# Attention over a graph on one core: edge tiles in two buffers, a reordered head and a tail in row blocks

### What does this kernel compute?

```python
# x: (1354, 256), adj: (1354, 1354), 8 heads of 256
q = (x @ Wq).reshape(h, n, d)      # k and v in the same way
a = einsum('hnd,hmd->hnm', q, k) * d ** -0.5 + adj + adj
mask = adj == 0.0
a = where(mask, 0, softmax(where(mask, -1e6, a)))
out = einsum('hnm,hmd->hnd', a, v).transpose(1, 0, 2).reshape(n, h * d) @ Wout
return layernorm(x + out)
```

### What was edited?

Edge tiles have two buffers instead of three, so the load that follows step i is that of tile i+2, not i+3; the order in which the adjacency is made into edges moves with it. At the start, one tile of values instead of four stands ahead of the first scores, the rest follows behind the first four steps; the first head's keys are loaded once the first part of the rows has been spilled, and its queries near the end of the spills. At the end, the last of the 88 tiles is transposed by TensorE rather than in blocks and by DMA, and the last group's projection, addition and transposition back are done in three blocks of rows, each with its statistics.

```diff
-EDGES = 3
+EDGES = 2
-V_FIRST = (0, 1, 2, 3)
-V_BEHIND = ((4, 5), (6, 7), (8,), (9, 10))
+V_FIRST = 0
+V_BEHIND = ((1, 2, 3, 4), (5, 6, 7, 8), (9,), (10,))
...
+        END = H * TILES - 1
+        END_ROWS = 3 * SQ
+        ENDS = ((0, 5, 0), (5, 10, 1), (10, 11, 2))
+        ROW_BLOCKS = ((0, P), (P, 2 * P), (2 * P, COLS[-1]))
+        BLOCK_BANK = (6, 7, 1)
...   SyncE: in the loop of the spills
+                    if n == HEAD_SPILLS:                  # 2 * DC = 4
+                        head_spilled(sp)
+                        sp.dma_start(kraw[:, :, :], kscr[:, :, 0:N]).then_inc(k_loaded, 16)
+                    if n == SPILLS - 3:
+                        sp.wait_ge(spilled[0], 16 * len(range(0, SPILLS, BUFS)))
+                        sp.dma_start(qraw[:, :, 0:N], qscr[:, :, 0:N]).then_inc(q_loaded, 16)
...   SyncE: behind it
-            store_values(0)
-            spilled_all(sp)
-            sp.dma_start(kraw[:, :, :], kscr[:, :, 0:N]).then_inc(k_loaded, 16)
-            sp.wait_ge(pads_done, 2)
-            sp.dma_start(qraw[:, :, 0:N], qscr[:, :, 0:N]).then_inc(q_loaded, 16)
-            for t in V_FIRST[1:]:
-                store_values(t)
+            store_values(V_FIRST)
...   SyncE: in the 88 steps
-                if s == TOGETHER[j] - 1:
+                if i == END - 1 or s == TOGETHER[j] - 1 and i < END:
                     sp.wait_ge(blocked, i + 1)
                     shuffle(GROUPS * h + j)
...   GpSimd and ScalarE: the first head's second half of the values one step earlier
-                if t in (4, 5):
+                if t in (4, 5) and i != 5:
                     split_v(h, t - 4)
+                if i == 4:
+                    split_v(h, 1)
...   TensorE: the end
+            def turn_end():
+                pe.wait_ge(normed, END + 1)
+                for n, (k0, k1, bank) in enumerate(ENDS):
+                    for k in range(k0, k1):
+                        rows, at = min(P, N - k * P), bank * BANK + (k - k0) * END_ROWS
+                        last = nc.tensor.transpose(ps[0:rows, at:at + END_ROWS],
+                                                   prob[END % 2][0:END_ROWS, k * P:k * P + rows],
+                                                   ident[0:END_ROWS, 0:END_ROWS])
+                    if n in (0, 2):
+                        last.then_inc(end_turned, 1)
...
+            rows_back(0)
             project(g - 2)
+            turn_end()
             attend(g - 1, 0, TILES)
-            for n in range(3):
-                rows_back(n)
+            rows_back(1)
+            rows_back(2)
             project(g - 1)
             attend(g, 0, HALVES[0][1])
             rows_back(3)
             attend(g, HALVES[1][0], TILES)
-            project(g)
-            for n in (4, 5):
-                rows_back(n)
+            project_block(0)
+            project_block(1)
+            rows_back(4)
+            project_block(2)
+            rows_back(5)
+            rows_back(6)
...   VectorE: the end
-            product_low(g)
-            add(g)
-            for n in (4, 5):
-                statistics(n)
-            finish(1, TILES - 3, TILES)
+            for b in range(3):
+                block_low(b)
+            block_add(0)
+            block_add(1)
+            statistics(4)
+            block_add(2)
+            statistics(5)
+            finish(1, TILES - 3, TILES - 2)
+            statistics(6)
+            finish(2, TILES - 2, TILES - 1)
+            finish(3, TILES - 1, TILES)
```

More of the change, by code:

```diff
@@ L188, in program, with block_y @@
         xt_nodes = ((0, EARLY_X * P), (EARLY_X * P, N))
-        PAIRS = ((0, 1), (2, 3), (4, 5), (6, 7), (8, 9), (10,))
-        PAIR_BANK = (3, 0, 1, 2, 3, 0)
-        PAIR_GROUP = (0, 1, 2, 3, 4, 4)
+        PAIRS = ((0, 1), (2, 3), (4, 5), (6, 7), (8,), (9,), (10,))
+        PAIR_BANK = (3, 3, 0, 1, 2, 3, 0)
+        END = H * TILES - 1
[3 more added lines that the diff above has]
+        BLOCK_BANK = (6, 7, 1)
+        def block_y(b):
+            n0, n1 = ROW_BLOCKS[b]
+            return ps[:, BLOCK_BANK[b] * BANK:BLOCK_BANK[b] * BANK + DC * (n1 - n0)].rearrange("p (c n) -> p c n", c=DC)
         def sem(name):
@@ L218, in program @@
         blocked = sem("blocked")
+        end_turned, end_hi, end_lo = sem("end_turned"), sem("end_hi"), sem("end_lo")
         moved = [sem(f"moved{b}") for b in range(2)]
@@ L275, in edge_buf, with head_spilled, by_blocks, end_piece @@
             return b, E_IN[b] + 16 * (i // EDGES)
+        HEAD_SPILLS = 2 * DC
+        def head_spilled(engine):
+            for b in range(BUFS):
+                engine.wait_ge(spilled[b], 16 * len(range(b, HEAD_SPILLS, BUFS)))
+        def by_blocks(g):
+            return WIDE[g % GROUPS] - (SQ if g == GROUPS * H - 1 else 0)
+        def end_piece(n):
+            k0, k1, bank = ENDS[n]
+            rows = min(P, N - k0 * P)
+            got = ps[0:rows, bank * BANK:bank * BANK + (k1 - k0) * END_ROWS].rearrange("p (k a i) -> p k a i", a=3, i=SQ)
+            hi, lo = (p[0:rows, k0:k1, 0:3 * WIDE[-1]].rearrange("p k (a w) -> p k a w", a=3)[:, :, :, 2 * SQ:3 * SQ]
+                      for p in (pt_hi_t, pt_lo_t[(GROUPS * H - 1) % 2]))
+            return got, hi, lo
         def spilled_all(engine):
@@ L353, in load_wout @@
                              ).then_inc(wo_loaded, 16)
-            values_spilled(sp, CG * 2)
-            load_values(0)
-            load_wout(0)
             def shuffle(g):
@@ L367, in shuffle @@
                 for a in range(2):
-                    w = min(WIDE[j], COLS[j] - a * WIDE[j])
+                    w = min(by_blocks(g), COLS[j] - a * WIDE[j])
                     for q in range(4):
@@ L385, in _ @@
                         store_values(n)
+                    if i == 0:
+                        values_spilled(sp, CG * 2)
+                        sp.wait_ge(pads_done, 2)
+                        load_values(0)
+                        load_wout(0)
                 if t == 7 and h < H - 1:
@@ L433, in _ @@
                 nc.gpsimd.memset(edge[n % EDGES][3 * SQ:P, :], 0.0).then_inc(edge_clear, 1)
-            spilled_all(pool)
             pool.wait_ge(edge_clear, 2)
+            pool.wait_ge(spilled[0], 16 * len(range(0, SPILLS, BUFS)))
             nc.gpsimd.memset(qraw[:, :, N:NP], 0.0).then_inc(pads_done, 1)
             pool.wait_ge(pads_done, 1)
+            pool.wait_ge(spilled[1], 16 * len(range(1, SPILLS, BUFS)))
             nc.gpsimd.memset(vraw[2 * SQ:P, TILES - 1, :], 0.0).then_inc(pads_done, 1)
@@ L483, in _ @@
             pool.wait_ge(q_ready, 2)
+            spilled_all(pool)
             nc.gpsimd.memset(pt_lo_t[0][3 * SQ:P, TILES - 1, :].bitcast(FP32), 0.0).then_inc(pt_clear, 1)
@@ L491, in shuffle_last @@
                 dst = pt_lo_t[g % 2][:, :, :].bitcast(FP32)
-                pool.wait_ge(blocked, h * TILES + 2 * j + TOGETHER[j])
+                pool.wait_ge(blocked, min(END, h * TILES + 2 * j + TOGETHER[j]))
                 pool.wait_ge(pt_clear, min(g, 1) + 1)
@@ L562, in evacuate @@
                                      ).then_inc(v_free, 1)
[L564 to L570, removed]
+            for s in range(2):
+                act.wait_ge(set_full[s], PARTS * USES)
+            for c in range(3):
+                split_k(0, c)
+                evacuate(v_pieces(V_FIRST)[c])
+            evacuate(v_pieces(V_FIRST)[3])
             act.wait_ge(consts, 3)
@@ L615, in _ @@
                 h, t = i // TILES, i % TILES
-                if t in (4, 5):
+                if t in (4, 5) and i != 5:
                     values_high(h, t - 4)
+                if i == 4:
+                    values_high(h, 1)
                 if (t == 0 or t % 2 == 1 and t >= 3) and begun(i) >= 0:
@@ L628, in _ @@
                     evacuate(n)
+                if i == END:
+                    normalise(i)
                 if t in (2, TILES - 1) and begun(i) >= 0:
@@ L632, in _ @@
                     high(begun(i + 1), 0)
-                normalise(i)
+                if i < END:
+                    normalise(i)
                 if t in (4, 6, 8) and begun(i) >= 0:
@@ L637, in _, with end_high, deviation @@
                     evacuate(n)
+            def end_high(n):
+                got, hi, _ = end_piece(n)
+                act.wait_ge(end_turned, min(n, 1) + 1)
+                act.wait_ge(pt_lo, 2 * (GROUPS * H - 1) + min(n, 1) + 1)
+                nc.scalar.activation(hi, got, ACT.Copy).then_inc(end_hi, 1)
+            def deviation(t0, t1):
+                act.wait_ge(mean_done, t1)
+                nc.scalar.activation(std[:, t0:t1], mv[:, t0:t1, 1], ACT.Sqrt, bias=eps[:, :]).then_inc(std_done, 1)
             g = GROUPS * H - 1
             high(g - 1, 1)
-            product_high(g - 1)
             high(g, 0)
             high(g, 1)
-            act.wait_ge(mean_done, TILES - 3)
-            nc.scalar.activation(std[:, 0:TILES - 3], mv[:, 0:TILES - 3, 1], ACT.Sqrt, bias=eps[:, :]
```

(84 more changed lines are left out.)

### Where does the old version spend its time?

One profiled execution on the slowest core, in us unless ns is written; L12 is line 12 of the kernel. 1 busy time (PEld: TensorE's weight loads), 2 busy tenths in 40 slices (PEclk: granted clock), 3 DMA queues, 4 the chain that ended last, 5 costly groups with the idle time before them and its releaser, 6 DMA issues.

```text
span 967.2 us, 14641 instructions
## 1 busy us (share of the span) xinstructions
PE 923.3 (95%) x5588; PEld 844.2 (87%) x5588; DVE 627.4 (65%) x822; ACT 516.6 (53%) x590; POOL 420.9 (44%) x554
## 2 busy tenths in 40 slices
PE   6999998978999999999999999999999999999975
PEld 6999986856999999999999999999999999999975
DVE  5533312125687778786778777787778777778655
ACT  4333334436566565665675666576466665675430
POOL 0001001036545854484467356545854484457220
PEclk9999999999999999999999999999999999999987
DMA  8699988675789798969888978789798969878741
GB/s 300 240 378 355 337 300 316 221 225 139 203 222 211 212 244 185 266 141 260 197 231 167 281 189 221 208 229 198 226 237 186 259 146 260 190 183 167 168 76 57
DMA packets 176701, 213.59 MB, mean 221 GB/s; under 512 B 124248, under 2 KB 145286, under 8 KB 174584
## 3 DMA queue, kind: packets, MB, share of 16 engines
q1 hardware_dynamic: 161784, 184.02, 65.1%
q0 software_dynamic: 14848, 28.64, 16.0%
HBM read 110.70 MB, written 42.29 MB: 158 GB/s over the span
## 4 chain that ended last, share of the span: by engine, by line
PE 79%; DVE 8%; DMA 4%; ACT 4%; issue 3%; SPq 2%; DVEq 0%; ACTq 0%
PE ps L910 31%; PE ps L889 27%; PE ps L854 12%; PE ps L869 4%; PE ps L923 4%; DVE pt_lo L735 4%; DMA v_spill<-v_out 3%; DVE den L713 2%; ACT pt_hi L595 2%; SPq L371 1%; ACT prob L577 1%; DMA land<-in_wk 1%; DMA pt_lo<-turned 0%; ACT o_hi L603 0%; DVE prob L705 0%
## 5 line engine op out<-in xcount | busy, mean ns | idle before, releaser
L910 PE MATMUL ps<-pt_hi,v_hi 128*128 128x256 f32 (+3 forms) x880 | 256.7, 292 | 11.6 <-DVE pt_lo L735 11.6
L910 PE MATMUL ps<-pt_hi,v_lo 128*128 128x256 f32 (+3 forms) x880 | 255.1, 290 | 0.0
L910 PE MATMUL ps<-pt_lo,v_hi 128*128 128x256 f32 (+3 forms) x880 | 254.9, 290 | 0.0
L500 POOL DMA_DIRECT2D pt_lo<-turned x320 | 197.8, 626 | 100.3 <-PE ps L910 51.9
L577 ACT ACTIVATE prob<-prob,nmin 128x1354 f32<-128x1354 f32 x88 | 125.8, 1430 | 197.1 <-DVE nmin L705 196.1
L889 PE MATMUL ps<-k_hi,q_hi 128*128 128x512 f32 x528 | 195.0, 369 | 2.0 <-DVE nmin L705 2.0
L889 PE MATMUL ps<-k_lo,q_hi 128*128 128x512 f32 x528 | 195.1, 369 | 0.0
L889 PE MATMUL ps<-k_hi,q_lo 128*128 128x512 f32 x528 | 194.0, 367 | 0.0
L910 PEld LDWEIGHTS ps<-pt_hi,v_hi 128*128 128x128 f32 (+1 forms) x880 | 167.9, 191 | 15.2 <-issue 15.2
L459 POOL TENSOR_TENSOR q_hi<-qraw,zeros 128x256 fp32r<-128x256 f32 x88 | 68.7, 781 | 245.0 <-PE ps L889 203.0
L910 PEld LDWEIGHTS ps<-pt_lo,v_hi 128*128 128x128 f32 (+1 forms) x880 | 167.9, 191 | 0.0
(11 more groups left out here) (83 smaller groups left out, 1256.7 us busy)
## 6 DMA issues: line engine op xcount, KB each, us to landing
edge<-e_spill SPq DMA_DIRECT2D x85, 677.0 KB, 6.2
pt_lo<-turned SPq DMA_DIRECT2D x192, 88.0 KB, 4.9
pt_lo<-turned POOLq DMA_DIRECT2D x192, 88.0 KB, 4.4
kraw<-k_spill SPq DMA_DIRECT2D x8, 1354.0 KB, 7.8
qraw<-q_spill SPq DMA_DIRECT2D x8, 1354.0 KB, 12.3
v_spill<-v_out SPq DMA_DIRECT2D x40, 256.0 KB, 3.8
vraw<-v_spill SPq DMA_DIRECT2D x8, 1280.0 KB
e_spill<-edge SPq DMA_DIRECT2D x11, 677.0 KB, 8.3
```

Of the source, the lines that this page charges most:

```text
L500: pool.dma_start(dst[SQ * q:SQ * q + SQ, 0:nb, a * WIDE[j]:a * WIDE[j] + w], src[SQ * a:SQ * a + SQ, q:BLOCKS:4, 0:w]).then_inc(moved_last ...
L910: last = nc.tensor.matmul(o_ps[:, d, 0:c], v2[a][0:rows, k, d * P:(d + 1) * P], p, start=k == 0 and n == 0, stop=k == TILES - 1 and n == 2)
```

### How long did it take before?

| | |
|---|---|
| time, median of 3 (lowest, highest) | 967.64 us (967.47, 970.04) |
| profiled execution: its time / its span | 969.05 us / 967.2 us |
| busy: TensorE / VectorE / ScalarE / GpSimd | 923.3 / 627.4 / 516.6 / 420.9 us |
| mean granted TensorE clock | 0.983 |
| edge tile from memory, 677 KB: median from issue to landing (85 loads) | 6.2 us |
| edge tile to memory, 677 KB: median from issue to landing (11 stores) | 8.3 us |
| bias of a tile on VectorE, mean | 1627 ns |

### What did the forecast say?

It took TensorE to set the time in the middle, busy 923.3 of 967.2 us, with any wait before it paid in full. Tail, head and middle summed as 967.6 - 15 + 3 + 50 = 1006 us, range 966 to 1040.

### Faster or slower?

New time over old: 1.111, so slower.

The changed kernel takes 1075.65 us (median of 4, 1072.11 to 1077.22) against 967.56 us: a ratio of 1.111, 95% interval 1.1087 to 1.1134. Its profiled execution took 1076.77 us, with a span of 1075.0 us and a mean granted clock of 0.942.

A forecast was written before the change was run, and what follows sets the result against it.

The forecast's parts named there:

- The two late loads per head: Middle: edge loads queued behind a shuffle delay scores twice per head, some 5 and 4 us; at most 67, counted 50.
- The start: Head of the kernel: gains from earlier keys and later values, loses to loads waiting for stores; estimated at +3 us.
- The first step: Head: every adjacency load waits for the store issued just before it (8.3 us), so the loop exceeds its roughly 10 us period.
- the last step: Head: the first scores wait for the last edge tile; part of the +3 us.
- The tail: End: shuffle leaves the chain, row blocks overlap; most of 17 idle us and a little of the clock gained, about -15 us.
- The other side: Middle: shuffles drain faster, late loads hide, only the tail's 15 us count: 955 us; faster by over 0.3% had chance 0.14.

### Why the direction was right and the size wrong

The kernel went from 967.6 to 1075.7 us; the prediction said slower, 1006 us, at most 1040. The main cause is that an edge tile's load, issued on SyncE's queue behind a shuffle of 9 to 12 us, serves with two buffers the tile whose scores have just ended, so that bias and next scores wait for it. With two buffers kept and that load issued ahead of the shuffle, the time fell from 1075.65 to 990.35 us: 85 of the 108 us. Another 23 us are the start; the ends, without the buffers, gave 2 us. The step that failed is the price of a late load: TensorE's wait and nothing else, at two places per head. The waits came out near the 50 us counted; what came on top of them in the middle did not stand in the sum, and the start cost 23 us instead of 3.

1. *The two late loads per head, priced at 67 us at most and counted as 50, since a stalled TensorE leaves the queues time to drain.* The place was right. So, nearly, was the count as far as it is a sum of waits: in the changed kernel TensorE waited 28.9 us ahead of the scores behind a head's last tile and 25.1 us behind its third, 54 us together, 4.1 and 3.1 us each where 5 and 4 had been priced. One such load landed 4.5 us after its issue, where 6.2 were priced; the shuffle ahead of it took 11.98 us, 12.62 before, so that the queue itself hardly drained faster. The failed step is that such a wait costs its length and no more. With the load moved ahead of the shuffle at these two places alone, the kernel took 1009.46 us, 66 us less. In the two traces, 68 us apart, the waits ahead of scores there and elsewhere in the middle shrank by 48 us (55.0 to 7.3), and TensorE's busy time for the same work fell by 27 (956.2 to 929.0), while its waits for splits grew by 7. That these 66 us lie beside the 67 priced before the cut is chance, since the 67 held waits alone.

2. *The loads behind the other three shuffles, priced at nothing.* They cost 19 us beyond the two, 1009.46 against 990.35 us. There TensorE hardly waits for the bias itself. With the load ahead of the shuffle at the two places alone, VectorE's bias still waited 66.2 us for edge tiles, TensorE only 7.3 us ahead of scores behind the first (2.0 with all five ahead), but 12.8 us for the split of the attention output, which the projection needs (2.4 with all five). So the late bias holds up TensorE mostly through VectorE's splits behind it.

3. *The clock, left out of the middle.* In the kernel after, the granted clock between 440 and 980 us is 0.96, where it had been 1.00; of the two levels, 2.4 and 1.2 GHz, TensorE has the lower one for a while behind 14 of the 15 waits that the late loads put ahead of the scores, as in the 18 score matmuls that took 5.22 instead of 3.70 us. TensorE is busy for 956.2 us with the late loads and for 927.2 with all loads ahead of the shuffles, 29 us for the same work. When unused matmuls filled the two stalls of a head, the clock returned to 1.00 and the time fell by 12 us, to 1063.51. So about 12 us of the cost hang on the clock alone, by this one run. The rest of the 29 came back as waits: VectorE's bias waited for the late loads as long as before (154.5 against 148.7 us), and the heads kept 99.5 to 101.3 us. The Trainium skill's page "TensorE: Matmul & The Clock Gate", section "HAM oscillation — how this bites in real kernels", describes a wait for a DMA in each round of a loop that returns TensorE to half its clock each time; the trace agrees for 14 of these 15 waits of 2.5 to 4.9 us, and behind one of 2.68 us the clock stayed at 1.00.

4. *The start, priced at +3 us.* With two buffers, the loads ahead of the shuffles and the start as changed, the kernel took 990.35 us, 23 us above the changed kernel with three buffers (966.91). The first step was the right one: each load waits for the store just issued, and the loop falls behind its period of 10 us. Its size was not worked through, and the last step was another: the first scores waited for the queries, not for the last edge tile. Spill to spill the loop took 11.1 to 17.1 us instead of 10, the lag added up over the spills, and the queries' load, behind them in the same queue, was issued at 153.42 us and took 14.2 us to land, so that TensorE stood still for 23.8 us ahead of the first scores. When the next spill was issued ahead of the load, all of it went: 965.94 us with two buffers.

5. *The tail, priced at -15 us.* From the last tile's bias to the end it took 53.1 us before, 54.0 in the changed kernel and 54.1 in it with three buffers. The shuffle did leave the chain, as forecast. But the tile for the high parts has a single buffer, so the last group's split had to wait for the attention ahead of it; and the split of that attention's output, which the projection needs, was queued on ScalarE and VectorE behind the last group's splits. The last attention began 27.8 us after the last tile's bias (with three buffers), where it had begun 25.3 us after it. From there to the end the row blocks gained 1.6 us, less than these 2.5. With the projection's split ahead of the second half of the last group's, the same work in another order, it began 21.7 us after the bias, and the kernel took 962.3 us. Idle time of TensorE was counted as a gain without asking which wait would end last once the shuffle was gone.

6. *The other side, 955 us if the loads hid behind attention work.* They did not. With the loads ahead of the shuffles, the start's loads behind the next spill and the end in the other order, two buffers give 960.58 us.

The terms as measured: 967.6 + 66 + 19 + 23 - 2 = 1074 us, against 1075.7 measured. They are steps of one chain of kernels, from the changed one back to the one before, so they had to add up; taken in another order the single terms differ, as the 12.5 and 19 us of the other three shuffles show. By them the forecast's error of 70 us has the middle for 35 (66 + 19 instead of 50), the start for 20 and the tail for 13. How much of a stall's cost is clock at each single place was not tried.

### What carries over to other kernels?

A buffer count says little by itself: ask at which place of an in-order queue the load stands that refills the buffer, and what stands ahead of it; moving the loads ahead of the shuffles, and at the start behind the next spill, was worth as much as the third buffer (965.94 against 966.91 us). A wait put into a loop can cost more than its length: here 48 us of waits went together with 27 us of slower matmuls. Lags in a queue with waits on fresh stores add up. When a transfer is taken off the end of a kernel, list the splits and single buffers that the next wait hangs on, in queue order, before its time is counted as gained.

### What did the runs show of the hardware?

Extra matmuls that nothing uses made a kernel faster by 12 us, by keeping the granted clock at 1.00 instead of 0.96 through waits of 2 to 5 us. And issuing the eight transfers of a shuffle, 80 to 132 KB each, held SyncE's queue for 6.4 to 12.4 us, though one lands in the median 4.9 to 5.8 us after its issue. The Trainium skill's page "DMA: Bandwidth & Descriptors", section "Issuing engines are not separate DMA queues", calls the time to start a DMA usually small beside the DMA itself. Here one start took 0.8 to 1.6 us on average over a shuffle, and the eight together took longer than one transfer; that set the order in which the edge tiles arrived.
